# Half of the encoder's weight blocks and the lin_weight loads issued from ScalarE's queue, the edge lists behind them

## The chip, the cores and the metric

The kernel runs on one core of one Trainium2 chip. The metric is the device time of one execution in microseconds: the median of three runs of the kernel before is 1533.91 (1533.52 to 1536.49). A core has TensorE (PE in the profile), VectorE (DVE), ScalarE (ACT), GpSimd (POOL) and SyncE (SP), each with an instruction stream of its own; they meet only in semaphores. Loads and stores are issued on the queue of SyncE (q1 in the profile), of ScalarE (q10) or of GpSimd (q0), and 16 DMA engines move them.

## What is computed

A layer over 1250 nodes with 1024 features: layer norm, then the sum of a graph convolution and an attention mixer, then a mixture of eight experts. Only the start of the graph convolution is touched:

```
h    = sigmoid(xn @ wenc.T + benc)          # wenc [500, 1024]
h2   = h @ conv_weight                      # [500, 500]
agg  = segment_sum(h2[src] * edge_weight[:, None], dst)   # 21250 edges
hout = agg + h @ lin_weight.T               # lin_weight [500, 500]
p    = hout @ wdec.T + bdec
```

xn is the layer norm of x. Everything is float32; products are made of a high part (fp32r) and the rest, in three matmuls each.

## The kernel before, in words

The nodes are T = 10 tiles of 128 rows. The kernel opens with the graph encoder (the stage here), runs then five passes of attention products over the ten tiles with the edge work woven in, then the mixer's output and the experts.

The instruction order of each engine is written out by hand, and every wait is a semaphore with a fixed count. The opening goes like this:

- `wenc` is loaded in four blocks of 125 rows by 4096 bytes (RE = 125) into four buffers `unit_in`: the two halves of `wraw`, `za[:, 1]` and `kv_sb`. All of these come from SyncE's queue, L453 to L457, with x tile 1 between the second and the third block, and x tile 0 ahead of them. Then benc, broadcast to 128 partitions (L458).
- TensorE turns each block (`turn_wenc`, L1921, eight transposes), ScalarE copies the high part (`wenc_high`, L1567), VectorE makes the rest (`wenc_low`, L871). `turn_wenc(2)` waits for `wenc_low(0)`, `turn_wenc(3)` for `wenc_low(1)`.
- The buffers are used a second time: the two halves of `conv_w` (250 rows of 2000 bytes as 125 partitions by two) go into the first two as soon as their blocks are turned (L459 to L463), and the two halves of `lin_w` into the last two (L464 to L468), in this order on SyncE's queue, each with a wait for `unit_turned`. Behind them SyncE issues five short vectors (L470), then x tile 2, the first chunk of Wq, x tile 3, the second chunk of Wq (L471 to L474). The first chunk waits for `conv_low(0)`, the second for `conv_low(1)`, x tile 3 for the norm of tile 1.
- TensorE's order (L1991 to L2009): turn wenc 0 and 1, turn x tile 0, turn wenc 2 and 3, the first half of `encode(0)` (12 matmuls), the turns of the first lin half (`turn_lin(0)`, `turn_lin(1)`), turn x tile 1, the second half of `encode(0)`, the turns of the second lin half, then the loop over tiles.
- ScalarE's order (L1629 to L1641): `wenc_high` 0 and 1, x tile 0 out to DRAM (`x_out(0)`, a store on its queue, L1598), `wenc_high` 2 and 3, `conv_high` 0 and 1, `lin_high` 0 to 3, x tile 1, the first sigmoid.
- VectorE's order (L1024 to L1037): `norm_x(0)`, the rests of wenc and of x tile 0, `norm_x(1)`, `conv_low` 0 and 1, `lin_low` 0 to 3, `norm_x(2)`, `x_low(1)`, `enc_sum(0)`. `edge_extremes` is the first to read the edge lists, after tile 4 (L1052).

ScalarE's queue opens with a store of 128 rows of zeros (the pad row block of `hout_d`, L1556) and the three edge lists src, dst and edge_weight (L1560 to L1564). 21250 edges are 166 rows of 128 and two more, so each list comes as 128 rows of 512 bytes, 38 rows of 512 bytes (R2 = 38), and one row of two values: nine transfers. An instruction that issues a transfer stays on its engine until the transfer is accepted.

Of the kernel before, what the change touches and what calls it, by code (L numbers as in the profile page):

```python
# [17 lines left out]
def build(nc, x, src, dst, edge_weight, wenc, benc, wdec, bdec, conv_w, lin_w,  # L18
# [6 lines left out]
    EMB = conv_w.shape[0]  # L25
    E_ = src.shape[0]
    KE = 4
    RE = EMB // KE
# [32 lines left out]
    with ExitStack() as ctx:  # L61
# [6 lines left out]
        def sem(name):  # L68
            return ctx.enter_context(nc.semaphore(name))
# [8 lines left out]
        def slot_hi(s, a=0, b=D, r=P):  # L78
            return W[0:r, s * 2 * D + a:s * 2 * D + b]
# [18 lines left out]
        def unit_pairs(s0, low, n, r=P):  # L98
            two = W[0:r, s0 * 2 * D:(s0 + 2) * 2 * D].rearrange("p (s c) -> p s c", s=2)[:, :, low * D:(low + 1) * D]
            return two.rearrange("p s (a n) -> p s a n", a=2)[:, :, :, n * RE:(n + 1) * RE]  # L100
# [61 lines left out]
        unit_in = [wraw[:, 0, :], wraw[:, 1, :], za[:, 1, :], kv_sb[:, 0:D]]  # L162
# [113 lines left out]
        unit_loaded = [sem(f"unit_loaded{v}") for v in range(4)]  # L276
# [145 lines left out]
        def _(sp):  # L422
            def load_x_tile(t):
                u = t % 2
                if t >= 2:
                    sp.wait_ge(g_zn, t - 1)
                if t == T - 1:
                    sp.wait_ge(padded, 1)
                    d = sp.dma_start(raw[0:TAIL, u, :], x[t * P:N, :])
                else:  # L430
                    d = sp.dma_start(raw[:, u, :], x[t * P:(t + 1) * P, :])
                d.then_inc(raw_loaded[u], 16)
# [17 lines left out]
                d.then_inc(wraw_loaded[c % 2], 16)  # L450

            load_x_tile(0)
            for n in range(2):  # L453
                sp.dma_start(unit_in[n][0:RE, :], wenc[n * RE:(n + 1) * RE, :]).then_inc(unit_loaded[n], 16)
            load_x_tile(1)
            for n in range(2, 4):
                sp.dma_start(unit_in[n][0:RE, :], wenc[n * RE:(n + 1) * RE, :]).then_inc(unit_loaded[n], 16)  # L457
            sp.dma_start(bias[:, 1, 0:EMB], benc.partition_broadcast(P)).then_inc(bias_loaded[1], 16)  # L458
            for n in range(2):  # L459
                sp.wait_ge(unit_turned, n + 1)  # L460
                sp.dma_start(unit_in[n][0:RE, :].rearrange("p (a n) -> p a n", a=2)[:, :, 0:EMB],
                             conv_w[2 * n * RE:(2 * n + 2) * RE, :].rearrange("(a p) n -> p a n", p=RE)).then_inc(
                                 unit_loaded[n], 16)  # L463
            for n in range(2):  # L464
                sp.wait_ge(unit_turned, n + 3)
                sp.dma_start(unit_in[2 + n][0:RE, :].rearrange("p (a n) -> p a n", a=2)[:, :, 0:EMB],
                             lin_w[2 * n * RE:(2 * n + 2) * RE, :].rearrange("(a p) n -> p a n", p=RE)).then_inc(
                                 unit_loaded[2 + n], 16)  # L468
            for n, v in enumerate((gq, betaq, gk, betak, bfk)):
                sp.dma_start(crow[KD * n:KD * n + KD, :], v.rearrange("(j p) -> j p", p=P)).then_inc(cols_loaded, 16)  # L470
            for t in range(2, T):  # L471
# [1080 lines left out]

        @block.scalar
        def _(act):
            act.wait_ge(edge_step, PADS_SET)
            act.dma_start(hout_d[T * P:(T + 1) * P, :], bias[:, 1, 512:512 + EMB]).then_inc(h2_stored, 16)  # L1556
            for n, v in enumerate((src, dst, edge_weight)):
# [9 lines left out]
            def wenc_high(n):  # L1567
                act.wait_ge(unit_turned, n + 1)
                for h in range(2):
                    frm = acc[n % 2][:, h * 512:(h + 1) * 512].rearrange("p (s a c) -> p s a c", s=2, c=P)[:, :, :, 0:RE]  # L1570
                    last = act.copy(unit_pairs(2 * h, 0, n), frm)
                last.then_inc(w_hi, 1)

            def conv_high(n):
                act.wait_ge(unit_loaded[n], 32)
                halves = "p (a n) -> p a n"
                act.copy(slot_hi(4 + n, r=RE).rearrange(halves, a=2)[:, :, 0:EMB],
                         unit_in[n][0:RE, :].rearrange(halves, a=2)[:, :, 0:EMB]).then_inc(w_hi, 1)
# [13 lines left out]
            def x_out(t):  # L1592
                u = t % 2
                if t >= 2:
                    act.wait_ge(xT_stored[u], 16 * (t // 2))
                act.copy(ot[:, u, :], tp[:, :]).then_inc(gx_hi, 1)
                act.wait_ge(gx_hi, 2 * t + 2)
                act.dma_start(xT_d[t, :, :], ot[:, u, :]).then_inc(xT_stored[u], 16)  # L1598
# [25 lines left out]
            def w_high(c):  # L1624
                act.wait_ge(wraw_loaded[c % 2], 16 * (c // 2 + 1))
                chunk_free(act, c)
                act.copy(slot_hi(ring(c)), wraw[:, c % 2, :]).then_inc(w_hi, 1)  # L1627

            wenc_high(0)  # L1629
            wenc_high(1)  # L1630
            x_high(0)
            x_out(0)
            wenc_high(2)
            wenc_high(3)
            conv_high(0)
            conv_high(1)
            for n in range(4):
# [768 lines left out]
```

## Time and profile before

| | us |
|---|---|
| median of three runs | 1533.91 |
| profiled execution, its own time | 1534.78 |
| its span | 1533.1 |
| PE busy | 1342.8 |
| DVE busy | 876.9 |
| ACT busy | 585.4 |
| POOL busy | 555.3 |

The profiled execution is one execution; the span goes from its first to its last instruction. In the order of time, a row has start, length, engine and line, operation, and in brackets how long the engine sat idle before it and what released it. A transfer has a row for its issue (SPq, ACTq), and its landing is seen in the row of what waited for it.

### The profile page before, as it was taken

What the parts mean: (1) busy time and instruction counts of PE and PEld (TensorE: products, weight loads), DVE (VectorE), ACT (ScalarE), POOL (GpSimd) and SP (SyncE); (2) the same over time, 40 slices, a digit from 0 to 9 for tenths busy, and PEclk for the clock granted to TensorE, in tenths of its full rate; (3) what the DMA queues carried; (4) which work ended last, traced back from release to release, by engine and by line L of the source; (5) the groups of instructions that cost most, each with busy time, mean ns of one, the idle gap of its engine ahead of it and who ended that gap; (6) DMA issues with size and microseconds to landing.
All of it is one profiled execution on the core that took longest, in us unless ns stands there. A gap on an engine that the chain in (4) does not pass through costs nothing.

```text
span 1533.1 us, 18857 instructions
## 1 busy us (share of the span) xinstructions
PE 1342.8 (88%) x6831; PEld 1136.2 (74%) x6831; DVE 876.9 (57%) x1734; ACT 585.4 (38%) x877; POOL 555.3 (36%) x375
## 2 busy tenths in 40 slices
PE   3699888999999999999989995199999964999996
PEld 2588667877888888888868884177777753898995
DVE  4466457767666544455234444567777647667662
ACT  2233244656655545444333433011111120555562
POOL 0000154655655566566223321334645510112111
PEclk9799989999999999999999996599999965899998
DMA  4444365777786766777453522522322122688984
GB/s 155 136 151 147 136 185 161 191 197 247 223 236 203 206 197 193 209 205 204 119 166 122 157 97 80 151 73 77 111 89 95 70 81 88 215 236 247 265 244 79
DMA packets 85116, 246.93 MB, mean 161 GB/s; under 512 B 16295, under 2 KB 31433, under 8 KB 85035
## 3 DMA queue, kind: packets, MB, share of 16 engines
q1 hardware_dynamic: 46736, 139.86, 28.2%
q0 software_dynamic: 20624, 69.53, 19.6%
q10 hardware_dynamic: 17674, 36.48, 6.5%
q8 instruction: 48, 0.79, 0.2%
q14 instruction: 34, 0.27, 0.1%
HBM read 181.90 MB, written 63.93 MB: 160 GB/s over the span
## 4 chain that ended last, share of the span: by engine, by line
PE 64%; DVE 14%; issue 9%; DMA 7%; ACT 4%; POOL 1%; ACTq 0%; POOLq 0%; DVEq 0%; SPq 0%
PE acc L2157 8%; PE acc L2158 8%; PE acc L2160 8%; PE acc L2336 2%; PE mB L2052 2%; PE mB L2051 2%; PE acc L2337 2%; PE acc L2338 2%; PE tp L2038 2%; PE mB L2240 1%; DMA za<-in_L_gnn_lin_weight_dram 1%; PE mB L2242 1%; PE mB L2241 1%; DVE W L1001 1%; DMA za<-in_L_gnn_wenc_dram 1%
## 5 line engine op out<-in xcount | busy, mean ns | idle before, releaser
L2157 PE MATMUL acc<-W,xh_all 128*128 128x512 f32 x800 | 323.3, 404 | 0.1
L2158 PE MATMUL acc<-W,xh_all 128*128 128x512 f32 x800 | 315.7, 395 | 0.0
L2160 PE MATMUL acc<-W,xl_all 128*128 128x512 f32 x800 | 249.9, 394 | 0.0
L660 POOL TENSOR_TENSOR xl_all<-raw,xh_all 128x1024 fp32r<-128x1024 f32 x50 | 120.7, 2414 | 312.5 <-ACT xh_all L1664 307.2
L671 POOL DMA_INDIRECT W<-h_d,edge_cols x170 | 166.0, 976 | 185.3 <-PE mB L2052 141.9
L1001 DVE SCALAR_TENSOR_TENSOR W<-W,edge_cols 128x500 fp32r<-128x500 f32 x170 | 116.8, 751 | 133.5 <-ACT W L1731 133.4
L2157 PEld LDWEIGHTS acc<-W,xh_all 128*128 128x128 f32 x800 | 153.0, 191 | 31.9 <-issue 1.5
L2160 PEld LDWEIGHTS acc<-W,xl_all 128*128 128x128 f32 x800 | 152.2, 190 | 33.0
L2158 PEld LDWEIGHTS acc<-W,xh_all 128*128 128x128 f32 x800 | 153.0, 191 | 30.4 <-issue 0.5
L1731 ACT ACTIVATE W<-W,edge_cols 128x500 fp32r<-128x500 f32 x170 | 106.5, 703 | 119.2 <-PE mB L2052 105.0
L918 DVE TENSOR_TENSOR W<-wraw,W 128x1024 fp32r<-128x1024 f32 x48 | 74.2, 1556 | 45.4 <-ACT W L1627 45.2
L1664 ACT CAST xh_all<-raw 128x1024 fp32r<-128x1024 f32 x50 | 52.6, 1052 | 110.4 <-PE acc L2160 103.0
L2336 PE MATMUL acc<-xh_all,W 128*128 128x256 f32 x256 | 75.7, 296 | 2.4 <-DVE xl_all L1497 2.4
L2337 PE MATMUL acc<-xh_all,W 128*128 128x256 f32 x256 | 74.9, 293 | 0.0
L2338 PE MATMUL acc<-xl_all,W 128*128 128x256 f32 x256 | 74.9, 293 | 0.0
L778 POOL DMA_INDIRECT raw<-xf_d,kv_sb x16 | 15.7, 980 | 149.6 <-PE tp L2326 90.5
L1075 DVE SCALAR_TENSOR_TENSOR za<-acc,bias 128x1024 f32<-128x1024 f32 x30 | 36.7, 1223 | 57.2 <-PE acc L2160 57.2
L1627 ACT CAST W<-wraw 128x1024 fp32r<-128x1024 f32 x48 | 49.5, 1042 | 39.4 <-DMA wraw<-in_L_mix_Wfq_dram 7.8
L789 POOL DMA_INDIRECT out_dram<-ot,kv_sb x16 | 26.5, 1656 | 101.6 <-DMA out_dram<-ot,kv_sb 57.6
L681 POOL DMA_INDIRECT hout_d<-kv_sb,row_i x34 | 61.1, 1796 | 5.7 <-issue 5.7
L2336 PEld LDWEIGHTS acc<-xh_all,W 128*128 128x128 f32 x256 | 51.7, 202 | 3.1 <-DVE xl_all L1497 2.8
L2337 PEld LDWEIGHTS acc<-xh_all,W 128*128 128x128 f32 x256 | 51.9, 203 | 0.3
(400 smaller groups left out, 3021.8 us busy)
## 6 DMA issues: line engine op xcount, KB each, us to landing
wraw<-in_L_ffn_w_dram SPq DMA_DIRECT2D x32, 512.0 KB
raw<-xT_d SPq DMA_DIRECT2D x30, 512.0 KB, 4.4
za<-in_L_ffn_w_dram SPq DMA_DIRECT2D x16, 512.0 KB
zn<-in_L_ffn_w_dram SPq DMA_DIRECT2D x16, 512.0 KB
xT_d<-ot ACTq DMA_DIRECT2D x10, 512.0 KB, 2.6
qT_d<-ot ACTq DMA_DIRECT2D x10, 512.0 KB, 3.6
kT_d<-ot ACTq DMA_DIRECT2D x10, 512.0 KB, 4.3
raw<-kT_d SPq DMA_DIRECT2D x10, 512.0 KB, 4.7
```

The source lines that it names most:

```text
L660: nc.gpsimd.tensor_tensor(xl[n % 2], raw[:, n % 2, :], xh[n % 2].bitcast(F32), ALU.subtract).then_inc(x_lo, 1)
L671: nc.gpsimd.indirect_dma_start(rows_at(v, k).bitcast(F32), None, h2_d[:, :], bass.IndirectOffsetOnAxis(ap=src_t[:, c:c + 1].bitcast(U32), ...
L681: nc.gpsimd.indirect_dma_start(hout_d[:, :], bass.IndirectOffsetOnAxis(ap=row_i[:, v:v + 1].bitcast(U32), axis=0), agg_out[v % 2], None, c ...
L918: dve.tensor_tensor(slot_lo(s), wraw[:, c % 2, :], slot_hi(s).bitcast(F32), ALU.subtract).then_inc(w_split, 1)
L1001: dve.scalar_tensor_tensor(rows_at(v, k), rows_at(v, k).bitcast(F32), w_t[:, c:c + 1], rows_hi_at(k).bitcast(F32), ALU.mult, ALU.subtract) ...
L1731: act.activation(rows_hi_at(k), rows_at(v, k).bitcast(F32), ACT.Copy, scale=w_t[:, c:c + 1]).then_inc(row_hi, 1)
L2157: pe.matmul(to, xh[u][:, xk], slot_hi(s, 512 * h, 512 * h + 512), start=k == 0, stop=False)
L2158: pe.matmul(to, xh[u][:, xk], slot_lo(s, 512 * h, 512 * h + 512), start=False, stop=False)
L2160: last = pe.matmul(to, xl[u][:, xk], slot_hi(s, 512 * h, 512 * h + 512), start=False, stop=k == KD - 1)
L2336: pe.matmul(to, slot_hi(s, w, w + P), xh_all[:, xk], start=k == 0, stop=False)
L2337: pe.matmul(to, slot_lo(s, w, w + P), xh_all[:, xk], start=False, stop=False)
L2338: last = pe.matmul(to, slot_hi(s, w, w + P), xl_all[:, xk], start=False, stop=k == KD - 1)
```

## The change

Blocks 1 and 3 of wenc are issued by ScalarE, ahead of the pad and the edge lists, and blocks 0 and 2 by SyncE. Both lin halves are issued by ScalarE, each behind a `wenc_high`, with the same counts of `unit_turned`. Nothing else is moved.

```diff
@@ SyncE
             load_x_tile(0)
-            for n in range(2):
+            for n in (0, 2):
                 sp.dma_start(unit_in[n][0:RE, :], wenc[n * RE:(n + 1) * RE, :]).then_inc(unit_loaded[n], 16)
             load_x_tile(1)
-            for n in range(2, 4):
-                sp.dma_start(unit_in[n][0:RE, :], wenc[n * RE:(n + 1) * RE, :]).then_inc(unit_loaded[n], 16)
             sp.dma_start(bias[:, 1, 0:EMB], benc.partition_broadcast(P)).then_inc(bias_loaded[1], 16)
...
-            for n in range(2):
-                sp.wait_ge(unit_turned, n + 3)
-                sp.dma_start(unit_in[2 + n][0:RE, :].rearrange("p (a n) -> p a n", a=2)[:, :, 0:EMB],
-                             lin_w[2 * n * RE:(2 * n + 2) * RE, :].rearrange("(a p) n -> p a n", p=RE)).then_inc(
-                                 unit_loaded[2 + n], 16)
@@ ScalarE
         def _(act):
+            for n in (1, 3):
+                act.dma_start(unit_in[n][0:RE, :], wenc[n * RE:(n + 1) * RE, :]).then_inc(unit_loaded[n], 16)
             act.wait_ge(edge_step, PADS_SET)
...
+            def load_lin(n):
+                act.wait_ge(unit_turned, n + 3)
+                act.dma_start(unit_in[2 + n][0:RE, :].rearrange("p (a n) -> p a n", a=2)[:, :, 0:EMB],
+                              lin_w[2 * n * RE:(2 * n + 2) * RE, :].rearrange("(a p) n -> p a n", p=RE)).then_inc(
+                                  unit_loaded[2 + n], 16)
+
...
             wenc_high(2)
+            load_lin(0)
             wenc_high(3)
+            load_lin(1)
             conv_high(0)
```

## Rows read from the trace of the kernel before

**Rows 1.** The page: busy us, share of the span, instructions; then the 40 slices.
```profile
PE 1342.8 (88%) x6831; PEld 1136.2 (74%) x6831; DVE 876.9 (57%) x1734; ACT 585.4 (38%) x877; POOL 555.3 (36%) x375
...
PE   3699888999999999999989995199999964999996
```

**Rows 2.** Chain of waits, 0 to 120 us: start, length, what.
```profile
2.52 18.36 DMA za<-in_L_gnn_wenc_dram
20.92 1.94 PE acc L1927 x8
22.88 18.77 DMA za<-in_L_gnn_lin_weight_dram
41.70 1.20 PE mA L1937 x4
```

**Rows 3.** Order of time, 0 to 100 us: instructions released by the blocks, and the encode.
```profile
10.58 1.90 PE L1927 MATMUL acc<-ident,wraw 125*128 125x125 f32 x8 [10.58 <-DMA wraw<-in_L_gnn_wenc_dram]
...
15.32 1.93 PE L1927 MATMUL acc<-ident,wraw 125*128 125x125 f32 x8 [2.85 <-DMA wraw<-in_L_gnn_wenc_dram]
...
20.92 1.93 PE L1927 MATMUL acc<-ident,za 125*128 125x125 f32 x8 [1.96 <-DMA za<-in_L_gnn_wenc_dram]
...
25.58 1.93 PE L1927 MATMUL acc<-ident,kv_sb 125*128 125x125 f32 x8 [2.73 <-DMA kv_sb<-in_L_gnn_wenc_dram]
...
30.05 0.76 PE L1960 MATMUL acc<-W,xh_all 128*128 128x500 f32 x1 [2.54 <-DVE W L875]
...
31.58 1.03 ACT L1577 CAST W<-wraw 125x1000 fp32r<-125x1000 f32 x1 [2.97 <-DMA wraw<-n_L_gnn_conv_weight_dram]
...
34.12 0.39 PE L1962 MATMUL acc<-W,xl_all 128*128 128x500 f32 x1
...
35.99 1.02 ACT L1577 CAST W<-wraw 125x1000 fp32r<-125x1000 f32 x1 [3.39 <-DMA wraw<-n_L_gnn_conv_weight_dram]
...
41.70 1.20 PE L1937 MATMUL mA<-ident,za 125*125 125x125 f32 x4 [7.20 <-DMA za<-in_L_gnn_lin_weight_dram]
...
48.54 0.63 PEld L1937 LDWEIGHTS mA<-ident,kv_sb 125*125 125x125 f32 x4
```

**Rows 4.** Stages: window, length, busy by engine, granted PE clock, DMA share, GB/s.
```profile
16.00:20.00 4.00, 2.96 (x15) 2.56 (x13) 1.26 (x2) 2.06 (x4) 0.00 (x0) 1.00 0.32 131
...
28.00:36.00 8.00, 4.45 (x12) 3.36 (x12) 6.37 (x19) 1.64 (x4) 0.00 (x0) 1.00 0.33 117
38.00:46.00 8.00, 4.30 (x18) 4.21 (x19) 1.61 (x3) 1.16 (x2) 0.00 (x0) 0.50 1.03 238
```

**Rows 5.** DMA queues in 16:20, then in 28:36: packets, MB, share of 16 engines.
```profile
q1 hardware_dynamic: 127, 0.50, 30.7%
q10 hardware_dynamic: 45, 0.02, 1.8%
...
q1 hardware_dynamic: 484, 0.94, 32.9%
```

**Rows 6.** Issues in the order of time, on SyncE's and ScalarE's queues.
```profile
3.86 6.93 SPq L458 DMA_DIRECT2D bias<-in_L_gnn_benc_dram  x1
...
5.96 3.90 ACTq L1564 DMA_DIRECT2D bias<-in_edge_weight_dram  x1
...
22.88 4.03 SPq L466 DMA_DIRECT2D za<-in_L_gnn_lin_weight_dram  x1
...
27.54 3.44 SPq L466 DMA_DIRECT2D kv_sb<-in_L_gnn_lin_weight_dram  x1
...
31.02 3.99 SPq L470 DMA_DIRECT2D soft<-in_L_mix_gq_dram  x1
...
36.69 0.35 SPq L431 DMA_DIRECT2D raw<-in_x_dram  x1
```

**Rows 7.** ScalarE's first work, and VectorE's that bear on the moved loads, in time.
```profile
9.88 1.28 ACT L1571 ACT_TABLE_LOAD   x1 [9.88 <-issue]
...
12.52 1.06 ACT L1571 CAST W<-acc 128x500 fp32r<-128x500 f32 x2 [1.35 <-PE acc L1927]
...
29.82 1.27 DVE L829 BATCH_NORM_STATS2 bn<-raw 128x6 f32<-128x512 f32 x2
...
34.30 1.19 DVE L885 TENSOR_TENSOR W<-wraw,W 125x1000 fp32r<-125x1000 f32 x1
...
106.94 0.42 DVE L924 CAST bias<-bias 128x512 f32<-128x512 int32 x1
```

## The prediction, made before the result was known

> **What bounds the kernel now.** I read the page's busy times first, then the chain of waits over the first 120 us, then the order of time there, then the DMA views. TensorE is busy 88% of the span, but not at its start, and the change touches only the start. [rows 1] The chain names it: two pieces are weight loads, one of 18.36 us that ends at 20.92 and one of 18.77 us that ends at 41.70, when the first half of lin_weight has landed; the whole opening hangs on these loads. [rows 2] I call the four encoder blocks w0 to w3, the conv halves c0 and c1, the lin halves l0 and l1.
>
> When they land is seen by the instruction that waits for each: w0 10.58, w1 15.32, w2 20.92, w3 25.58, c0 31.58, c1 35.99, l0 41.70. l1 shows no waiter: TensorE reaches it at 48.54 straight from the encode matmuls, so it landed by then. From l0's landing to there lies 6.84 us: turns of l0 and of x tile 1, then 12 matmuls. The first half of encode(0) runs from 30.05 and is done by some 34.5, so TensorE stands idle for 7.20 us before l0. [rows 3] That wait, and nothing else in the opening, ends last.
>
> Why so slow: while only these blocks move, the DMA share is 0.32 to 0.33, that is 5.2 of 16 engines, at 131 and 117 GB/s; while 128-row tiles also move it is 1.03. [rows 4] So a 125-row block runs on five engines, and these are the same for all blocks, since consecutive ones come one after the other. The queue lines give a price per packet on one engine: 16:20, 127 packets of q1 (SyncE's queue) take 30.7% of 16 engines x 4 us, so 0.155 us for 4096 B; 28:36, 484 packets take 32.9% of 16 x 8 us, 0.087 us for 2000 B; q10 (ScalarE's) moves 45 packets in 1.8% of 16 x 4 us, 0.026 us for 512 B. [rows 5]
>
> The same stretch shows how one engine serves two queues. The edge lists' second parts have 38 rows, which divide by 2 and not by 4, 8 or 16. q1's 127 packets are 25 on each of five engines; q10's 45 are 22 each if they lie on two engines: about one packet of q10 for each of q1. It must be two among the five: the share stays 0.32, and on idle engines 114 such packets would take 114/2 x 0.026 = 1.5 us, while they still move at 16 to 20 us. [rows 4, 5] This is the reading on which I rest most.
>
> **The change, part by part.** What bounds the loads is five engines, not a queue, and the bytes stay the same; so a second queue can only reorder. I count packets on the two busiest of the five. SP's ring in the new order: x0 8, w0 25, w2 25, x1 8, benc 8, c0 50, c1 50, x2 8, Wq chunk 0 8, x3 8. ScalarE's: w1 25, w3 25, pad 8, then lists 8, 19, 8, 19, 8, 19, store of xT(0) 8, l0 50, l1 50. One for one, in time of landing (rings and rows from the code):
>
> Fixed part: before, w0 lands at 10.58 after 33 large packets (5.1 us), 8 of pad (0.7) and some 19 small (0.5); 4.3 us are start and receipt. Then w1 lands at 4.3 + 50 x 0.155 = 12.1, w0 at 4.3 + 66 x 0.155 = 14.5 (3.9 later than now), w3 at 4.3 + 100 x 0.155 = 19.8, w2 after 8 pairs with pad (0.242 each) at 21.7. TensorE needs w2 then w3: 21.7 + 2 x 1.94 = 25.6, against 27.5 now, and encode(0) starts 2.5 us behind that as now, at 28.1 for 30.05. This gain of 2 us is worth nothing: TensorE then waits for l0 longer.
>
> l0 is issued by ScalarE behind wenc_high(2), near 25, and before on SP at 22.88, so the wait is passed as soon as now. [rows 6] But on ScalarE's ring it stands behind the lists. x1 goes with 8 small packets: 8 x 0.181 = 1.4, to 23.2. The other 73 small ones go with benc and 65 packets of c0 and c1: 73 x 0.113 = 8.2, to 31.4. The store of xT(0): 8 x 0.242 = 1.9, to 33.3. Only now l0 begins on these two engines. 27 of its packets alternate with the rest of c1 (27 x 0.174 = 4.7, to 38.0), 23 with x2, Wq chunk 0 and x3 (23 x 0.242 = 5.6, to 43.6). These three now stand ahead of l0's end. Before, SP issued them at 36.69 and later, held up by the issues of l0, l1 and gq (4.03, 3.44 and 3.99 us), and on the five engines they ran behind l1. x2 has no wait of its own left once the lin loads are gone from SP; Wq chunk 0 waits for conv_low(0), which follows norm_x(1): 29.82 to 34.4 and conv_low after it to 35.5 now, about a microsecond or two earlier then. It comes in time to lie ahead of l0's end. [rows 6, 7]
>
> To that comes the slowing by the other eleven engines. l0's gap now is 5.71 us and c1's 4.41 us, so 1.3 us; l1's is at most 6.84, so at most 2.4; 3.7 us for four tiles, 0.9 each, at 238 GB/s in all. [rows 3, 4] I take 0.9 each for Wq chunk 0 and x3 and half of that for x2, which moves early: 2.3 us. l0 lands at 45.9, against 41.70: 4.2 us late. Bounds: no slowing at all, 43.6, 1.9 late; four tiles of it, 47.3, 5.6 late.
>
> Then 6.84 us as now to the turns of l1, at 52.7; l1 itself has 8 pairs with Wq chunk 1 and 42 alone, 1.9 + 3.7 + 0.9 behind l0, at 52.4: just in time. The granted clock is 0.50 (1.2 GHz) in 38:46 behind the idle TensorE, so the 6.84 us hold the slow clock already. [rows 4] From there the order is the old one: lin_low(3), norm_x(2), x_low(1), enc_sum(0), sigmoid, turn_h(0); I carry the shift through to the end whole, as the chain runs on without slack through VectorE there.
>
> **Costed at nothing.** The edge lists land about 32 instead of by 24; edge_extremes reads them at 106.94. benc lands well ahead of enc_sum(0). ScalarE's own issue of the two blocks takes some 0.35 us each before it has work. Its issues of the last lists may be held up: the last of them took 3.90 us, and benc's on SP 6.93. ScalarE then was free at 9.86 and first needed at 12.5; now it is needed at 16.4, so 5 to 6 us of stall are covered, with a table load of 1.28 us. [rows 6, 7] If that cover goes, the encoder splits slip, under l0's landing.
>
> The profiled execution is 1534.78 (span 1533.1), 0.9 over the median of 1533.91. 1534.78 + 4.2 = 1539.0; for the median, 1533.91 + 4.2 = 1538.1.
>
> **Rivals.** *The lists don't hold l0 up.* An engine might clear many small packets at one turn. For it: ScalarE's queue then passes l0 early. Against it: the 45 against 127 packets. l0 would start near 27 on all five engines, alternate with the convs for 100 x 0.087 = 8.7 us, and land near 38. But everything stands ahead of l1 all the same, and of its 6.84 us gap nothing is lost: it lands at 48.5 plus x2, Wq chunk 0 and a bit of x3 (2.9) minus one tile's slowing (0.9), some 50: 1 to 2 us slower, near 1535.5.
> The Trainium skill (DMA: Bandwidth & Descriptors, "Queues, rings and completion order") says that an engine takes the queue rows in turn and drains a whole packet of typically 9 to 17 descriptors before it switches. By that rule a 19-row list part would be gone in two turns, and this rival would be the forecast; the trace, with 45 beside 127 recorded, speaks for one at a time.
>
> *l0 and l1 both early, faster.* Place: the ring behind the convs. If SP is held in its issues (as by gq 3.99 us) until the convs have gone, x2 and Wq chunk 0 fall behind l1, and if the lists don't hold l0 either, l0 lands by 38.5 and l1 by w2's 21.7 + x1, benc, store 3.4 + lists 2.1 + four gaps of 4.41 = 44.8. TensorE arrives at 38.5 + 6.84 = 45.3 instead of 48.54: 3.2 us faster, 1530.7. It decides from l0 before 38.5 and l1 before 45.4.
>
> *The queues add up.* Should ScalarE's blocks run on other engines than SP's, the eight blocks would be in by about 27 and TensorE's own work would set the opening: some 12 us faster, 1522. Against it stand the lists that crawl beside the blocks.
>
> *ScalarE stalls in issuing.* Behind 50 large packets the nine list DMAs could keep it to about 24 or beyond, so splits, encode(0) and the lin issues slip; l0 still starts no earlier than 33 on two engines. Up to 7 us slower, 1541.
>
> **Chances.** Forecast 0.60, its own range 1535.8 to 1539.5; stall 0.10; lists no matter 0.17; both early 0.09; queues add up 0.04. 0.2% is 3.07 us, about what a measurement can tell from no change. Slower by more: 0.48 of the forecast's and the stall, 0.58. Within: 0.12 + 0.17 + 0.03 = 0.32. Faster: 0.06 + 0.04 = 0.10. The range 1532.5 to 1540.5 leaves out the queues that add up, most of both early and the worst of the stall.
>
> **What would show it.** w1 before w0, w0 near 14.5, w2 behind w3; encode(0) near 28; TensorE idle from some 33 to l0 at 44 to 47; q10's small packets recorded to about 31; x2 issued before 30; c1 landing near 38 to 40; turns of l1 near 52.7, and a distance from there to the end as before. Wrong if l0 lands before 42, or if the DMA share between 8 and 20 us is above 0.4.

## The result, and the profile after

Over 20 runs each the changed kernel has a median of 1535.69 us (1533.59 to 1540.21) beside 1533.95 (1530.98 to 1537.13); the ratio is 1.0018, with a 95% interval of 1.0012 to 1.0025, that is 1.8 to 3.8 us slower. The forecast had 1538.1, 4.2 us slower, in a range of 1532.5 to 1540.5. The direction and the place were right; by the ratio the change costs 2.8 us, so the size was about one and a half times too large.

The profiled execution took 1540.21 us (span 1538.6), near the top of the 20, so its distance of 5.5 us to the profile before is no measure. First the order of time in its opening; a row is start, length, engine, line, operation, and what ended the idle time before it. The lines have moved by a few (L1930 is the old L1927, L1578 the old L1577, L1940 the old L1937).

```profile
6.60 1.29 DVE L822 BATCH_NORM_STATS2 bn<-raw 128x6 f32<-128x512 f32 x2 [4.15 <-DMA raw<-in_x_dram]
...
10.19 6.92 ACTq L1559 DMA_DIRECT2D bias<-in_dst_dram  x1
...
15.12 3.48 PE L1930 MATMUL acc<-ident,wraw 125*128 125x125 f32 x16 [15.12 <-DMA wraw<-in_L_gnn_wenc_dram]
...
20.29 2.02 ACT L1566 CAST W<-acc 128x500 fp32r<-128x500 f32 x4
...
22.79 1.90 PE L1930 MATMUL acc<-ident,za 125*128 125x125 f32 x8 [3.31 <-DVE W L868]
...
24.73 0.28 ACTq L1571 DMA_DIRECT2D za<-in_L_gnn_lin_weight_dram  x1
...
25.83 0.35 SPq L431 DMA_DIRECT2D raw<-in_x_dram  x1
...
28.89 0.76 PE L1963 MATMUL acc<-W,xh_all 128*128 128x500 f32 x1 [2.54 <-DVE W L868]
...
30.12 1.02 ACT L1578 CAST W<-wraw 125x1000 fp32r<-125x1000 f32 x1 [2.67 <-DMA wraw<-n_L_gnn_conv_weight_dram]
...
38.32 1.02 ACT L1578 CAST W<-wraw 125x1000 fp32r<-125x1000 f32 x1 [7.17 <-DMA wraw<-n_L_gnn_conv_weight_dram]
...
44.12 1.20 PE L1940 MATMUL mA<-ident,za 125*125 125x125 f32 x4 [10.84 <-DMA za<-in_L_gnn_lin_weight_dram]
...
50.80 0.63 PEld L1940 LDWEIGHTS mA<-ident,kv_sb 125*125 125x125 f32 x4
```

Against [rows 3]: w0 lands at 15.12 for 10.58, and w1 is in by then, since both are turned in one run of 16. encode(0) begins at 28.89 for 30.05, 1.2 us sooner. c0 is read at 30.12 for 31.58, c1 at 38.32 for 35.99. l0 lands at 44.12 for 41.70: TensorE waits 10.84 us for it where it waited 7.20. The turns of l1 begin at 50.80 for 48.54. The opening is 2.3 us longer, and it is all l0's landing; that lies inside the interval of the ratio.

The trace also keeps the moment at which each DMA engine reports its part of a load, as one increment of the load's semaphore. A 125-row block has five of them (beside one at its issue), a 128-row tile sixteen. l0's five stand at 38.77, 38.80, 38.99, 42.83 and 44.07: three of its engines were through 5 us before the last. In the kernel before they stand between 38.63 and 41.65. l1's last one is at 50.30, half a microsecond before its turns.

The DMA queues of the changed kernel in 16:20 (packets, MB, share of 16 engines), the stretch of [rows 5], and the stages as in [rows 4]:

```profile
q10 hardware_dynamic: 173, 0.27, 18.1%
q1 hardware_dynamic: 71, 0.29, 17.7%
```

```profile
16.00:20.00 4.00, 3.48 (x21) 3.24 (x20) 0.00 (x0) 1.01 (x1) 0.00 (x0) 1.00 0.36 141
...
28.00:36.00 8.00, 4.38 (x12) 3.29 (x12) 5.85 (x19) 1.02 (x1) 0.00 (x0) 0.71 0.45 152
...
38.00:46.00 8.00, 1.89 (x9) 1.89 (x10) 1.23 (x2) 1.60 (x2) 0.00 (x0) 0.50 0.56 187
```

Two queues carry blocks side by side, and the rate is 141 GB/s for 131 with one: the share is 0.36, 5.8 engines; the little above five I take for the parts of the lists that go over all 16. The second queue brought no second set of engines.

The other 3.2 us of this profile's distance come later. The issue of Wfk's third chunk stands at 367.80 before and 370.72 after, the one behind it at 396.99 and 400.35, the last store of xf at 1245.74 and 1251.19: the shift is 1.8 us at the issues near 180 us (178.12 and 179.94), 3.4 at 400, 5.5 at 1246. Where it grows, the granted clock of TensorE is lower than before:

```profile
340.00:380.00 40.00, 37.95 (x179) 31.12 (x178) 26.32 (x59) 25.13 (x53) 18.87 (x15) 1.00 0.79 258
960.00:1020.00 60.00, 25.55 (x116) 21.30 (x117) 32.06 (x73) 6.31 (x7) 16.37 (x7) 0.67 0.33 97
1100.00:1140.00 40.00, 36.15 (x197) 30.06 (x195) 30.11 (x70) 5.47 (x7) 20.92 (x10) 1.00 0.28 92
```

Those were before; the same three stretches after:

```profile
340.00:380.00 40.00, 37.66 (x171) 31.02 (x170) 25.86 (x54) 23.39 (x50) 15.86 (x13) 0.96 0.77 243
960.00:1020.00 60.00, 25.18 (x108) 21.17 (x108) 29.70 (x72) 5.60 (x6) 16.45 (x7) 0.60 0.37 108
1100.00:1140.00 40.00, 38.22 (x202) 32.38 (x202) 28.30 (x74) 4.46 (x6) 25.22 (x11) 0.96 0.35 118
```

The 20 runs put the whole at 1.8 to 3.8 us, and no one among them has a lower mean granted clock than the profiled execution, 0.924 (median 0.927). So I take these stretches as the clock of a single execution, not as the change; one profile of each can't prove it.

### The profile page after: what moved, and what is told of

Read it like the earlier page. It is cut to its first block, busy times and chain, and to the rows that moved or that the text cites. A ratio compares the mean times of both kernels' runs of the same rounds, so it can differ in the third digit from the quotient of the medians.

```text
span 1538.6 us, 18857 instructions
## 1 busy us (share of the span) xinstructions
PE 1345.1 (87%) x6831; PEld 1138.9 (74%) x6831; DVE 875.6 (57%) x1734; ACT 585.4 (38%) x877; POOL 556.2 (36%) x375
## 4 chain that ended last, share of the span: by engine, by line
PE 65%; DVE 13%; issue 9%; DMA 6%; ACT 3%; POOL 1%; ACTq 1%; DVEq 0%; POOLq 0%; SPq 0%
PE acc L2160 8%; PE acc L2161 8%; PE acc L2163 8%; PE acc L2339 2%; PE mB L2055 2%; PE mB L2054 2%; PE acc L2340 2%; PE acc L2341 2%; PE tp L2041 2%; PE mB L2243 1%; DMA za<-in_L_gnn_lin_weight_dram 1%; PE mB L2245 1%; PE mB L2244 1%; PE tp L2329 1%; PE acc L1963 1%
```

## The experiments

I name the readings A (one set of five engines serves both queues packet for packet, and what stands ahead of l0 in the two rings sets its landing) and B (ScalarE, held 6.92 us in one issue, is what is late). B arose from the profile after: the ninth list is issued at 18.65 and the first split comes at 20.29, where w0 was turned by about 17.0.

**wenc alone on ScalarE's queue.**

```diff
-            for n in range(2):
+            for n in (0, 2):
                 sp.dma_start(unit_in[n][0:RE, :], wenc[...]).then_inc(unit_loaded[n], 16)
             load_x_tile(1)
-            for n in range(2, 4):
-                sp.dma_start(unit_in[n][0:RE, :], wenc[...]).then_inc(unit_loaded[n], 16)
...
         def _(act):
+            for n in (1, 3):
+                act.dma_start(unit_in[n][0:RE, :], wenc[...]).then_inc(unit_loaded[n], 16)
```

> Only wenc blocks 1 and 3 go to ScalarE's queue, ahead of the lists; the lin halves stay on SyncE's, in the old place. Theory A (the same five engines serve both queues packet for packet, and what stands ahead of l0 sets its landing): the same packets lie ahead of l0 as in the kernel before, so l0 lands within 0.8 us of 41.7, the turns of l1 begin within 1 us of 48.5, encode(0) begins near 28.9 as in the changed kernel. Theory B (ScalarE being held in issuing the lists, 19 us, is what makes the changed kernel late): the stall is here too, so l0 lands late, at 43.5 or more, and the turns of l1 begin at 50.3 or more.

Order of time of this kernel: the held issue, l0's landing, l1's.

```profile
10.09 6.90 ACTq L1564 DMA_DIRECT2D bias<-in_dst_dram  x1
...
40.27 1.20 PE L1937 MATMUL mA<-ident,za 125*125 125x125 f32 x4 [7.86 <-DMA za<-in_L_gnn_lin_weight_dram]
...
46.89 0.51 PEld L1937 LDWEIGHTS mA<-ident,kv_sb 125*125 125x125 f32 x4 [0.20 <-DMA kv_sb<-in_L_gnn_lin_weight_dram]
```

ScalarE is held as long as in the changed kernel (6.90 for 6.92), and yet the opening is 1.7 us shorter than before (46.89 for 48.54). So the held ScalarE does not by itself make the opening late. In this kernel SyncE issues l0, so B is tested once more below, where ScalarE issues it. A had l0 within 0.8 us of 41.7 and it came 1.4 us sooner: a miss of A's arithmetic, which says equal packets, equal landing. encode(0) began at 28.10. Its single time was 1535.39, which says little, so I timed it again.

> The kernel with wenc blocks 1 and 3 alone on ScalarE's queue, timed. Its single profile had the opening 1.8 us shorter than before, in spite of a hold of 6.9 us in one list issue. If that holds and carries to the end, ratio 0.9988 (0.998 to 1.000) and again the turns of l1 near 46.9; if the one profile was luck, turns of l1 near 48.5 and ratio 1.000.

Turns of l1 at 46.96, l0 at 40.36: the opening repeats within 0.1 us. The ratio is 0.9993 (0.9980 to 1.0006): not told from no change, and it includes the expected 0.9988. So the wenc half alone costs at most 0.9 us and gains at most 3.1; most of the loss comes with the lin halves.

**The lin halves alone on ScalarE's queue** (the changed kernel with the wenc loads put back to SyncE).

> Only the lin halves go to ScalarE's queue; all four wenc blocks stay on SyncE's. Theory A: the lists are through by 24.4 as before and only the store of xT(0) stands ahead of l0, so l0 alternates with benc and c0 and lands early, 35.5 to 38; c0 and c1 pay for it, c1 lands at 43 to 46 for 35.99. The turns of l1 wait for l1 and for lin_low(0), which follows c1 on both splitting engines: they begin at 47.5 to 50. Theory B: no stall of ScalarE here, as before; it says nothing of c1 and expects the opening to be shorter, turns of l1 at 47 or less.

```profile
36.94 1.21 PE L1940 MATMUL mA<-ident,za 125*125 125x125 f32 x4 [2.40 <-DMA za<-in_L_gnn_lin_weight_dram]
...
47.38 1.02 ACT L1578 CAST W<-wraw 125x1000 fp32r<-125x1000 f32 x1 [9.78 <-DMA wraw<-n_L_gnn_conv_weight_dram]
...
50.37 1.18 PE L1940 MATMUL mA<-ident,kv_sb 125*125 125x125 f32 x4 [7.13 <-DVE W L885]
```

l0 lands 4.8 us sooner than before, at 36.94, as A had it: the lists are through by then. But c0 and c1 share the engines with l0 and l1, c1 is read at 47.38 for 35.99, and lin_low(0), which follows c1 on both splitting engines, becomes the wait: the turns of l1 begin at 50.37, 1.8 us late (expected 47.5 to 50, c1 43 to 46). So the same edit makes one load early and another the bound. Its one time was 1538.09, too few to price it. Neither half of the change alone lands l0 late (40.27 and 36.94 for 41.70): it takes both, the wenc blocks that push the lists back and the lin half that stands behind them.

**The lists behind everything.** The nine list loads of the changed kernel are issued after lin_high(1).

```diff
-            for n, v in enumerate((src, dst, edge_weight)):
...
             for n in range(4):
+                if n == 2:
+                    load_lists()
                 lin_high(n)
```

> The changed kernel with the nine list loads issued only after lin_high(1). Theory A: nothing but the pad and the store of xT(0) stands ahead of l0 on ScalarE's ring; l0 lands at 35 to 37.5, c1 near 40.5, l1 near 45.8, so the turns of l1 begin at 44.5 to 47 for 50.80 in the changed kernel and 48.54 before: the opening 2 to 4 us shorter than before, the time 0.998 of before. If l0's place in the ring were not the cause, l0 would stay at 44.

```profile
24.44 0.31 ACTq L1572 DMA_DIRECT2D za<-in_L_gnn_lin_weight_dram  x1
...
38.14 1.20 PE L1943 MATMUL mA<-ident,za 125*125 125x125 f32 x4 [5.14 <-DMA za<-in_L_gnn_lin_weight_dram]
...
40.89 1.03 ACT L1579 CAST W<-wraw 125x1000 fp32r<-125x1000 f32 x1 [8.34 <-DMA wraw<-n_L_gnn_conv_weight_dram]
...
48.13 0.70 PE L1943 MATMUL mA<-ident,kv_sb 125*125 125x125 f32 x4 [3.07 <-DMA kv_sb<-in_L_gnn_lin_weight_dram]
```

l0 lands 6.0 us sooner than in the changed kernel (38.14 for 44.12), 0.6 later than expected. This edit takes away the lists' packets and ScalarE's long issues at once, and two observations part them. l0's issue stands at 24.44 here and at 24.73 in the changed kernel. And l0's five increments now stand together, at 37.62 to 38.09, where the last two were 4 to 5 us behind the other three: a late ScalarE would delay all five engines alike, and the first three came only about 1 us sooner. So the lists did stand in its way in the ring, on two of the five engines as the prediction had it, and B explains at most about 1 us of the 6.0. But now l1 is the last, at 48.13 where I expected 45.8, and TensorE waits 3.07 us for it. The opening is 0.4 us shorter than before, and the ratio 0.9993 (0.9982 to 1.0004), where I had expected 0.998.

**The tiles held.** SyncE waits for l0's first turn before x tile 2 and Wq.

```diff
             for t in range(2, T):
+                if t == 2:
+                    sp.wait_ge(unit_turned, 5)
                 load_x_tile(t)
```

> The changed kernel, and SyncE waits for the first turn of l0 before it issues x tile 2 and what follows. Theory A: the last 23 packets of l0 on the two busiest engines then run alone, 0.087 for 0.242 us each, so l0 lands 3.6 us sooner than in the changed kernel, near 40.5, and the turns of l1 begin near 47.3. If x2, Wq chunk 0 and x3 do not stand in l0's way, l0 stays at 44.1.

```profile
36.90 1.02 ACT L1580 CAST W<-wraw 125x1000 fp32r<-125x1000 f32 x1 [6.51 <-DMA wraw<-n_L_gnn_conv_weight_dram]
...
39.63 0.91 PEld L1942 LDWEIGHTS mA<-ident,za 125*125 125x125 f32 x4 [6.69 <-DMA za<-in_L_gnn_lin_weight_dram]
...
46.86 0.63 PEld L1942 LDWEIGHTS mA<-ident,kv_sb 125*125 125x125 f32 x4
```

l0 lands at 39.63, 4.5 us sooner than in the changed kernel, with the lists where they were; turns of l1 at 46.86. The tiles and Wq do stand in l0's way, by more than the 3.6 us of their packets; c1 too is read 1.4 us sooner (36.90 for 38.32). Its one time was 1536.85, which does not show the shorter opening and is too few to deny it.

**Both out.**

> The changed kernel with both obstacles out: the lists behind lin_high(1), and x tile 2 with what follows held until the first turn of l0. If the two account for the lateness, l0 lands near 38 as with the lists last alone, l1 no longer shares with x2 and Wq and lands by 45, and the turns of l1 begin at 44.5 to 46 for 48.54 before: opening 2.5 to 4 us shorter, ratio 0.998. If something else binds l1 (the sum of bytes on five engines), it stays near 48 and the ratio at 0.9995.

```profile
36.11 1.20 PE L1945 MATMUL mA<-ident,za 125*125 125x125 f32 x4 [5.16 <-DMA za<-in_L_gnn_lin_weight_dram]
...
42.28 0.61 PEld L1945 LDWEIGHTS mA<-ident,kv_sb 125*125 125x125 f32 x4
```

The turns of l1 begin at 42.28, 6.3 us before [rows 3] and 8.5 before the changed kernel, better than expected. The ratio is 0.9976 (0.9965 to 0.9987), 3.7 us faster, up to 5.4: a part of the 6.3 us does not show in the time. Where it goes I did not settle; the shift is still there near 150 us (an enc_sum of VectorE at 148.26 for 154.98, 6.7 us).

**The engines freed.** Each 125-partition load is issued as two, of 112 and 13 partitions; the counts of the waits are doubled. Once on SyncE's queue alone, as before, once with the changed kernel's queues.

```diff
+    PARTS = ((0, 112), (112, RE))
...
-                sp.dma_start(unit_in[n][0:RE, :], wenc[n * RE:(n + 1) * RE, :]).then_inc(unit_loaded[n], 16)
+                for r0, r1 in PARTS:
+                    sp.dma_start(unit_in[n][r0:r1, :], wenc[n * RE + r0:n * RE + r1, :]).then_inc(unit_loaded[n], 16)
...
-                pe.wait_ge(unit_loaded[n], 16)
+                pe.wait_ge(unit_loaded[n], 32)
```

> The kernel before, all loads on SyncE's queue in the old order, but each 125-partition load issued as two: 112 partitions and 13. If the number of rows chooses the number of DMA engines (125 gives five, 112 gives 16, 13 gives 13), the DMA share in 8:20 rises from 0.32 to over 0.7 while blocks move, all four wenc blocks land by 17 us, l0 by 24, and the turns of l1 begin near 33 for 48.54, set by the work of TensorE, ScalarE and VectorE; the time falls by 12 to 16 us, ratio 0.990 to 0.992. If the blocks are slow for another reason (the memory, or one queue's rate), the landings stay within 2 us of before.

> The changed kernel with the same split in 112 and 13 partitions, so blocks 1 and 3 and the lin halves on ScalarE's queue. If the five engines are the whole trouble, the second queue is worth under 2 us either way beside the split kernel on SyncE's queue alone; ScalarE may be held longer in issuing (the list loads behind four more issues), which would show as a later first split, by up to 3 us. If two queues do help once the engines are free, the turns of l1 begin over 2 us sooner than in the split kernel on one queue.

The stage from 8 to 20 us in the kernel before and in the split kernel on SyncE's queue, then the split kernel's order of time.

```profile
8.00:20.00 12.00, 5.53 (x24) 4.77 (x24) 3.89 (x10) 4.40 (x7) 0.00 (x0) 1.00 0.37 140
8.00:20.00 12.00, 7.24 (x38) 6.01 (x37) 8.43 (x18) 7.58 (x12) 0.00 (x0) 0.91 1.06 268
```

```profile
16.23 1.07 PE L1932 MATMUL acc<-ident,kv_sb 125*128 125x125 f32 x8 [1.26 <-DMA kv_sb<-in_L_gnn_wenc_dram]
...
29.34 0.63 PEld L1942 LDWEIGHTS mA<-ident,kv_sb 125*125 125x125 f32 x4
...
39.16 1.22 PE L1976 MATMUL acc<-ident,za 128*125 128x128 f32 x4 [8.56 <-ACT za L1611]
```

The DMA share in 8:20 is 1.06 at 268 GB/s, where the kernel before has 0.37 and 140 in the same window. A block's increments confirm it: 29 for the two parts, 16 and 13, where the undivided block has five. w3 lands at 16.23 for 25.58, the turns of l1 begin at 29.34, 19.2 us before [rows 3] and 3.7 us better than expected. The last line is the first turn of h (`turn_h(0)`), which waits for the sigmoid; it stands at 58.37 in the kernel before, so the 19.2 us are still whole there. The time is 1515.45 us beside 1533.17, ratio 0.9884 (0.9864 to 0.9904): 15 to 21 us faster where I had expected 12 to 16, a version that beats both kernels. With the changed kernel's queues on top:

```profile
31.30 0.63 PEld L1945 LDWEIGHTS mA<-ident,kv_sb 125*125 125x125 f32 x4
```

The turns of l1 begin 2.0 us later than in the split kernel on one queue, and the median is 1517.23, ratio 0.9899 (0.9880 to 0.9919): the second queue is worth nothing here either. The row count was the trouble, not the queue.

## Why the prediction was right, and where it missed

- *What bounds*: right. l0's landing is the wait that ends last in both kernels (7.20, then 10.84 us of idle TensorE).
- *Five engines, the same for both queues*: right, and shown: two queues move 141 GB/s for 131 in 16:20, every 125-row block has five increments on either queue, and the split, which changes only the rows per transfer and so the number of transfers, gives 268 for 140 in 8:20.
The Trainium skill (DMA: Bandwidth & Descriptors, "Why a DMA increments its semaphore by 16 and not by 1") has the rule: the slowest dimension's largest divisor up to 16 is the number of engines. 125 gives five, and the traces agree (share 0.32 with 125 rows, 1.06 with 112 and 13).
- *Packet for packet*: right in the changed kernel. The packet counts gave w0 at 14.5 (15.12 measured), c1 at 38.0 (38.32), encode(0) at 28.1 (28.89), x2 issued before 30 (25.83), the turns of l1 6.84 us behind l0 (6.68). Taking the lists away brought l0 forward by 6.0 us, holding the tiles by 4.5. In the other kernels the same count missed by more: l0 by 1.4 us (wenc alone), l1 by 2.3 (lists last), c1 by 1.4 past its range (lin alone).
The Trainium skill (DMA: Bandwidth & Descriptors, "Queues, rings and completion order") has an engine drain packets of typically 9 to 17 descriptors in turn; by that the lists would hardly hold l0, and the 4 to 5 us by which two of l0's engines lag behind the other three (0.5 us with the lists last) speak for one recorded packet at a time.
- *The step that failed* is the size of what x2, Wq chunk 0 and x3 cost l0. The sum had 5.9 us for them: 3.6 for their packets on the busiest engine, and 2.3 for the slowing by the other eleven engines. Holding them back gave 4.5 us (44.12 to 39.63), and that is 1.4 of the 1.8 us by which the sum had l0 too late (45.9 for 44.12). I had priced the slowing from [rows 4], where four tiles came in one heap at a share of 1.03; after, they come one by one, and the share over the same 8 us is 0.56. So the sum gave 4.2 us for 2.4 at l0, and 2.3 in the opening.
The two parts can't be told apart cleanly. x3's last increment stands at 45.98, behind l0's 44.07, so its 7 packets that I counted ahead of l0's end (1.1 us) were not there. And c1, 38.0 by packets alone, is read at 36.90 with the tiles held, so some of the slowing lay before c1. That l0 came within 0.5 us of the 43.6 of the packets alone is in part two errors that cancel.
- *The stall of ScalarE* was costed at nothing for up to 6 us. It was more: the two longest issues took 4.03 and 6.92 us, ScalarE came free at 18.99 for 9.88, and w2's turn waited for VectorE until 22.79 though w2's last increment stands at 21.82. But l0's issue came only 0.3 to 1.8 us later than in the two kernels without the stall (24.73 for 24.44 and 22.95), still far ahead of its turn in the ring, so the stall cost l0 little or nothing: the lateness went under l0, as written.
- *The rival in which the lists don't matter* is out by their removal. (Its landing of l0 near 38 was not what its terms add to: 27 + 8.7 is 35.7.) That x2 and Wq would eat the gain by holding l1 is what the lists-last kernel shows: l0 early, l1 at 48.13. The *both early* rival was priced at 3.2 us; with both causes taken away the opening came 6.3 and the time 3.7 us shorter. *The queues add up* is out.
- *The forecast of l1 just in time* held: its last increment stands at 50.30, and TensorE came to it at 50.80 without idling. In the lin-alone kernel the new bound (lin_low(0) behind c1) was named ahead, but both its numbers came out past their ranges, c1 by 1.4 us and the turns of l1 by 0.4.

## What to carry to other kernels

Before moving a load to another queue, ask whether the queue or the DMA engines under it are the limit: a DMA share near 5/16 while large blocks move says that the number of rows lets only five engines work, and splitting off a remainder (112 and 13 of 125) was worth 1.2% where the second queue cost 0.2%. A second queue on the same engines reorders, and what is put ahead of the late load in either queue, down to lists of 512-byte rows, delays it packet for packet. Write the order of packets on the busiest engine out by hand: before any term for contention it gave the landings of the changed kernel within 0.8 us, while single landings of its variants missed by 1.4 to 2.3.

## What I had not expected of the hardware

- The wenc-alone kernel has the same packets ahead of l0 and lands it at 40.27 and 40.36 for 41.70, l1 at about 46.9. The rate in 8:20 is the same (139 and 140 GB/s for 140). I did not find where the 1.4 us come from.
- An issue of two list values held ScalarE for 6.92 us (6.90 in two other kernels), with two 125-row blocks ahead in its ring; in the lists-last kernel the nine issues took 0.30 to 0.36 us each.
- The granted clock is half (1.2 GHz) through all of 38:46 in both kernels, behind the idle wait for l0. TensorE is busy there for 4.30 of 8 us before and for 1.89 after. In 28:36 the changed kernel already has 0.71 for 1.00.
